# Another order of the pieces in a step of layers 2 and 4

**Trace summary.** How to read it: one execution, slowest core, us unless ns; L and a number is a source line. 1 busy time by engine, 2 the same in 40 slices (tenths; PEclk the granted TensorE clock), 3 DMA queues, 4 the chain that set the end, 5 groups by cost and what they waited for, 6 DMA issues and landing times.

```text
span 4254.6 us, 77191 instructions
## 1 busy us (share of the span) xinstructions
PE 3543.6 (83%) x29188; PEld 2591.0 (61%) x29188; DVE 2860.6 (67%) x5577; ACT 1899.6 (45%) x2979; POOL 1367.3 (32%) x1549
## 2 busy tenths in 40 slices
PE   3777777777777699999969999999999997999998
PEld 1444444444444477777747777777777775777776
DVE  5888878888785456556546666666666663777775
ACT  1334343343344255555524444444444443666665
POOL 7676766767663212112110101010101101222221
PEclk7898888988888799999979999999999998999999
DMA  2111111111110322222221111111111101222221
GB/s 74 33 40 35 35 38 33 41 35 36 38 31 17 96 68 64 65 67 64 61 68 34 39 32 40 31 42 31 40 31 40 30 26 35 73 75 73 71 75 50
DMA packets 367969, 203.00 MB, mean 48 GB/s; under 512 B 26736, under 2 KB 366832, under 8 KB 367216
## 3 DMA queue, kind: packets, MB, share of 16 engines
q1 hardware_dynamic: 345072, 181.29, 15.4%
q10 hardware_dynamic: 22528, 16.79, 1.4%
HBM read 28.10 MB, written 16.78 MB: 11 GB/s over the span
## 4 chain that ended last, share of the span: by engine, by line
PE 60%; DVE 24%; ACT 6%; issue 5%; DMA 1%; SPq 1%; ACTq 0%; DVEq 0%; POOL 0%
PE ring L468 42%; PE pOZ L468 9%; DVE nm L1003 8%; PE pY L468 7%; PE ring L568 2%; ACT prob L771 2%; DVE xb L1054 2%; ACT g L815 2%; DVE res L926 1%; DVE acc L1054 1%; DMA x<-xres 1%; DVE gs L1095 1%; DVE shared L1015 1%; DVE nmT L1010 1%; DVE gl L1096 1%
## 5 line engine op out<-in xcount | busy, mean ns | idle before, releaser
L1003 DVE TENSOR_REDUCE nm<-ring 128x4 f32<-128x1024 f32 (+1 forms) x896 | 1086.4, 1219 | 370.1 <-PE ring L468 356.8
L771 ACT ACTIVATE prob<-ring 128x1024 f32<-128x1024 f32 x896 | 914.1, 1024 | 635.9 <-PE ring L468 627.5
L468 PE MATMUL ring<-KS,QS 126*128 126x256 bf16 x4096 | 625.5, 270 | 199.6 <-DVE nm L1003 171.5
L468 PE MATMUL ring<-QS,KS 128*128 128x256 bf16 (+1 forms) x4096 | 604.6, 264 | 128.2 <-DVE nm L1003 85.7
L468 PEld LDWEIGHTS ring<-KS,QS 126*128 126x128 bf16 x4096 | 371.7, 101 | 388.6 <-DVE nm L1003 225.3
L468 PE MATMUL ring<-xnT,w_even 128*128 128x256 f32 x2304 | 540.1, 385 | 24.6 <-DVE nm L1003 18.3
L468 PEld LDWEIGHTS ring<-QS,KS 128*128 128x128 bf16 x4096 | 365.8, 100 | 246.7 <-issue 98.3
L468 PE MATMUL ring<-constb_sb 128*128 128x256 bf16 x2048 | 481.0, 276 | 38.6 <-DVE nm L1003 26.9
L468 PE MATMUL pOZ<-prob,V 128*32 128x256 f32 (+1 forms) x8192 | 499.8, 368 | 3.6 <-ACT prob L771 3.4
L468 PEld LDWEIGHTS ring<-xnT,w_even 128*128 128x128 f32 x2304 | 427.3, 192 | 87.7 <-DVE nm L1003 27.0
L1215 POOL TENSOR_SCALAR ve<-mv 128x2 f32<-128x2 f32 x128 | 29.2, 228 | 1090.3 <-issue 893.2
(11 more groups left out here) (170 smaller groups left out, 5298.2 us busy)
## 6 DMA issues: line engine op xcount, KB each, us to landing
QS<-parts SPq DMA_DIRECT2D x1152, 64.0 KB
KS<-parts SPq DMA_DIRECT2D x1152, 64.0 KB
xres<-xo SPq DMA_DIRECT2D x96, 128.0 KB, 1.9
x<-xres ACTq DMA_DIRECT2D x96, 128.0 KB, 2.0
x<-x_dram ACTq DMA_DIRECT2D x32, 128.0 KB, 2.1
QS<-nmT SPq DMA_DIRECT2D x256, 8.0 KB, 1.8
out_dram<-xo SPq DMA_DIRECT2D x32, 128.0 KB, 2.0
w_even<-w_dram SPq DMA_DIRECT2D x1, 4038.0 KB, 12.6
```

The lines of the kernel that those rows point to most:

```text
L468: return pe.matmul(out, lhsT, rhs, start=start, stop=stop, skip_group_check=loose)
L771: act.activation(B.prob[:, k % PROBS, :], tile[:, :], ACT.Exp, scale=SCALE).then_inc(done, 1)
L1003: dve.tensor_reduce(B.nm[:, b, h0:h0 + heads], tile[:, :].rearrange("p (h k) -> p h k", k=keys), AX.X, ALU.max, negate=True).then_inc(done, 1)
```

**Timings so far.**

- time, median of 3: 4258.02 us (4254.07 to 4259.0)
- profiled execution: 4256.71 us, span 4254.6 us
- TensorE matmuls busy: 3543.6 us, 83%
- VectorE busy: 2860.6 us, 67%
- ScalarE busy: 1899.6 us, 45%
- GpSimd busy: 1367.3 us, 32%
- chain that ended last: TensorE 60%, VectorE 24%, ScalarE 6%

**Reference program.**

```python
# layer 2 and layer 4, attention: causal, with rotary embedding
q, k = _apply_rotary(q, rope), _apply_rotary(k, rope)
scores = jnp.einsum('bhqd,bhkd->bhqk', q, k) * scale
scores = jnp.where(causal_mask, -jnp.inf, scores)
out = jnp.einsum('bhqk,bhkd->bhqd', jax.nn.softmax(scores, axis=-1), v)
...
# layer 2, feed-forward: hidden size 384, gated with silu
# layer 4, feed-forward: a router reads the last token, the best of 8 experts is chosen
# for the batch, gelu(x @ W1[e]) @ W2[e], scaled by 0.3, and an output projection
```

**Change tried.** In the second and the fourth entry of each list the pieces stand in another order. On TensorE the last value tile V5 comes behind T0 and A2 at the end of the step, M0 comes second in the step, and Y comes behind E0 and M1. ScalarE takes "oz" last, and E0's exponentials ahead of "high"; in layer 4 "hidden" comes ahead of "on". VectorE takes M0 first and the statistics later, and in layer 4 "chosen" comes ahead of M2 and "finish" behind M1. As slots follow the order, several tiles also take other slots. In layer 2 M1 had slot 0 behind O1; now it has slot 0 behind A1.

```diff
@@ ORDER
-    "A0 O0 A1 O1 Y M0 E0 M1 E1 M2 E2 V0 V1 M3 E3 M4 E4 V2 V3 M5 E5 F0 V4 V5 F1 T0 A2",
+    "A0 M0 O0 A1 O1 E0 M1 Y E1 M2 E2 V0 V1 M3 E3 M4 E4 V2 V3 M5 E5 F0 V4 F1 T0 A2 V5",
...
-    "A0 O0 A1 O1 F0 Y M0 R0 E0 M1 E1 M2 E2 V0 V1 M3 E3 M4 E4 V2 V3 M5 E5 F1 V4 V5 T0 A2",
+    "A0 M0 O0 A1 O1 F0 R0 E0 M1 Y E1 M2 E2 V0 V1 M3 E3 M4 E4 V2 V3 M5 E5 F1 V4 T0 A2 V5",
@@ SCALAR_ORDER
-    "load A0 on high E0 E1 middle E2 E3 E4 E5 F0 oz F1 T0",
+    "load A0 on E0 high E1 middle E2 E3 E4 E5 F0 F1 T0 oz",
...
-    "load A0 on F0 hidden high E0 choice E1 middle E2 E3 E4 E5 oz T0",
+    "load A0 hidden on F0 E0 high choice E1 middle E2 E3 E4 E5 T0 oz",
@@ VECTOR_ORDER
-    "stats O0 A1 M0 rest finish M1 M2 M3 M4 M5 F0 F1 T0 A2",
+    "M0 O0 A1 rest stats M1 finish M2 M3 M4 M5 F0 F1 T0 A2",
...
-    "stats O0 A1 finish M0 R0 rest M1 M2 chosen M3 M4 M5 F1 T0 A2",
+    "M0 O0 A1 R0 stats rest M1 finish chosen M2 M3 M4 M5 F1 T0 A2",
```

**Estimate beforehand.** The prediction took TensorE to set the pace, with only its waits able to change: 4258 - 12 (layer 2) + 31 (layer 4) = 4277 us, 8 times in 10 between 4248 and 4298 us.

**After the run.** The edit cost 1.8% of the run time.

The kernel after takes 4334.89 us (median of 4, 4334.54 to 4335.61), the kernel before 4258.51 us beside it. The ratio is 1.018 with a 95% interval from 1.0164 to 1.0196: the change costs 76 us. Its profiled execution has a span of 4332.6 us.

The account below looks back on a forecast made before the run.

Parts of the forecast that it names:

- E0: First score tile's exponentials; in layer 4 "high" now follows their table load (1.28 us) and prob (1.02 us).
- minus 12 us in layer 2: In layer 2 the third exponent tile starts about 0.4 us earlier than before, gaining 12 us in 31 steps.
- plus 31 us in layer 4: In layer 4 later starts of exponent tiles cost 1.0 us a step, 31 us in all.
- That layer 4 loses through VectorE: In layer 4 maxima come late by exponentials ahead of "high" and by "chosen": 1.0 us a step together.
- E3: Exponent tile in layer 4 needing the slot of "chosen", a 1.55 us chain now ahead of maxima: some 0.5 us more.
- The failed step: On TensorE no matmul is added or removed, so only its listed waits can change; transfers were put at nothing.
- three waits of 1.73 us: TensorE's waits in a layer 2 step before the change: 0.74 for nmT, 0.47 for on, 0.52 for nm.
- the slot that A1's rotation frees: In layer 2 M1 now takes the slot that A1's rotation frees (rt, 1.66 us); no wait was given.
- The strongest way to the other side: Layer 4's chain fits behind TensorE's work and layer 2 gains 1 us a step: 4235 us; chance of faster 0.2.

**Why the prediction was right in direction and wrong in size.**

The prediction was slower, 4277 us with a range up to 4298 us, as a sum of minus 12 us in layer 2 and plus 31 us in layer 4. Measured were 4335 us, 76 us more than before instead of 19. The miss of 57 us has three parts by the runs: 28 us that hang on layer 4's transfers, 23 us in layer 2, and about 6 us in layer 4 without the third of its transfers (4306.6 against 4269.4 us with layer 4 put back, 37 us instead of 31).

**Main cause.** In layer 4 the change puts the exponentials of the first score tile (E0), with the table load that they need, ahead of the rounding of queries and keys to bf16 ("high") on ScalarE. At the same time it moves M0, the first tile of scores for the maxima, to the front of the next step on TensorE, and M0 needs what "high" starts, by way of 18 transfers. That lengthens two rounds at once: the one over VectorE's maxima, and the one over the transfer queue, which then sets the step: 21.7 us instead of 20.23 us. With "high" put back ahead of E0 alone, most steps took 20.15 us and the kernel 4284.8 us, 50 us less than the 4334.9 us of the change; with M0 put back alone, 4299.7 us; with all of layer 4 put back, 4269.4 us.

**That layer 4 loses through VectorE: right, and nearly right in size.** The prediction let M1's maxima come late by the exponentials ahead of "high", and M2's by "chosen", 1.0 us a step together. With a third of the transfers left out, so that M0 waits for none, the step of layer 4 was 21.39 us against 20.23 us before, 1.16 us more; E2 and E3 waited 0.87 and 0.56 us. Two smaller waits of TensorE were missed and nearly cancel: before the change 0.42 us for nmT ahead of O0, which vanished, and after it 0.68 us of the router's tile R0 for the rotation of A1, which left the slot that R0 now takes.

On the table load, the Trainium skill, page "ScalarE: Activation LUTs", section "What ACT_TABLE_LOAD costs", gives about 1283 ns for the load and 1380 ns for a drain on top. The trace of the kernel after agrees with the first (1.28 us) and shows no drain on either side: the gelu ends at 3874.39, the load runs from 3874.41 to 3875.69, and E0's exponentials begin at 3875.71.

**The failed step: the sum counted waits on compute engines alone and put the transfers at nothing.** It left out that "high" starts a series of transfers and that the change moves their reader. The SyncE queue needs about 11.9 us to issue 18 of them, 0.66 us apiece. Before, 6.7 us lay between the end of the last issue and M0, of which the landing needs 1.7. The change starts the series 6.6 us later after M0, so the slack of 5.0 us was used up and the round from M0 to M0 became 21.7 us, in some steps more: in 28 steps the mean is 22.1 us, and two take 25.3 us, in which M0 waits 2.2 us and TensorE's granted clock over the 6 us from its start is 0.72 instead of 1.00. With 12 instead of 18 transfers the kernel took 4306.6 us: 28 us of the loss hang on the number of transfers, by issue time or by traffic, about 8 of them in the filling of layer 4's pipeline (98.2 against 90.4 us). Whether fewer transfers would also shorten the fill of the kernel before was not run. The transfers also explain what no engine's list shows: with "chosen" put back behind M2 the kernel took 4337.6 us, no gain, and with 12 transfers the same move went from 4306.6 to 4293.4 us.

**Layer 2: forecast 12 us faster, measured 11 us slower** (4269.4 against 4258.2 us with only layer 2 changed). The prediction let three waits of 1.73 us shrink by 0.4 us a step. The wait for nmT ahead of A0 and the one for "on" ahead of Y did vanish, and the one for nm fell from 0.52 to 0.24 us. But three new ones came, so that the step has 1.61 us of waits. Of these the prediction named the slot that A1's rotation frees, but gave no wait for it. Here are the waits of TensorE in one step of layer 2 after the change:

```profile
1744.03 0.71 PE L468 MATMUL ring<-w_odd,xnT 128*128 128x128 f32 x4 [0.18 <-DVE g L1107]
...
1746.08 0.38 PE L468 MATMUL ring<-constb_sb 128*128 128x256 bf16 x2 [0.40 <-DVE V L936]
...
1751.06 0.39 PE L468 MATMUL ring<-constb_sb 128*128 128x256 bf16 x2 [0.79 <-DVE rt L910]
...
1755.52 0.28 PE L468 MATMUL ring<-constb_sb 128*128 128x256 bf16 x1 [0.24 <-DVE nm L1003]
```

and of VectorE:

```profile
1745.45 0.49 DVE L936 TENSOR_TENSOR V<-ring,w_odd 128x128 f32<-128x128 f32 x2 [0.56 <-PE pOZ L468]
```

The values have two buffers, so VectorE may not write those of the batch two ahead until V5 has read the old ones. V5 now stands behind A2, so VectorE waits for it, and M0, which takes A2's slot, waits for VectorE (0.40). M1 waits 0.79 us for A1's rotation. The step came to 22.94 us instead of 22.79, 0.15 us more and not 0.4 less, some 5 us in 31 steps. The filling of the pipeline cost more: from layer 1's last store to layer 2's first it takes 107.5 us instead of 97.5. No single move was undone in layer 2.

**The fill: not in the sum at all.** M0 near the front of a step waits, in a layer's first steps, for transfers that no earlier work covers, and A1 of the next batches stands behind it. In layer 4 M0 waited once before the change:

```profile
3592.72 0.61 PE L468 MATMUL ring<-constb_sb 128*128 128x256 bf16 x2 [5.24 <-DMA KS<-parts]
```

and twice after it:

```profile
3602.67 0.61 PE L468 MATMUL ring<-constb_sb 128*128 128x256 bf16 x2 [9.47 <-DMA KS<-parts]
3623.90 0.61 PE L468 MATMUL ring<-constb_sb 128*128 128x256 bf16 x2 [3.00 <-DMA KS<-parts]
```

The fill of layer 4 grew from 86.0 to 98.2 us; with M0 put back it was 88.4 us. In layer 2 M0's waits in the fill were 8.39 and 3.48 us after the change and 5.64 us before, which fits the same cause, but M0 was not put back there.

**The strongest way to the other side, 4235 us by layer 4's chain hidden behind matmuls and 1 us a step gained in layer 2, did not come about:** in layer 4 E2 and E3 waited 0.86 and 0.57 us in the steps of the change, and layer 2 gained nothing. By its own terms it should have read 4227 us, 31 us less than 4258.

**What to carry to other kernels.**

When a piece moves in a software pipeline, follow what it starts, through the transfer queue too, to its next reader, and add up the whole round: work, issues, landing, reader. A queue that is idle for some microseconds a step has just that much slack for a later start and an earlier reader together: here 5.0 us, and 6.6 us were asked of it. If a step has two rounds of nearly the same length, taking one wait away shows nothing until the other is shortened as well; and a reader moved to the front of a step can cost again in each layer's fill, here about 10 us in layer 4.

**What the runs showed of the hardware.**

One issue of a 64 KB transfer on the SyncE queue takes 0.61 us in most rows, 0.66 us from one to the next, in the kernel before, where no engine is held up by it, as in the kernel after. 18 of them fill 11.9 us of a 20.2 us step although the core's transfers ran at only 69 to 74 GB/s. The time does not follow the bytes: two 8 KB transfers take 1.21 us to issue, and a 128 KB store 0.52 us. The prediction counted them as free.

The load of ScalarE's exp table does not wait for the tile that its ACTIVATE reads. In the kernel after it starts at 3874.41, 0.02 us behind the gelu, while TensorE's last matmuls for E0's tile start only at 3874.76. So it starts as soon as the instruction ahead of it is done, and its place in the order decides what it holds back: put ahead of "high" it delays that by the full 1.28 us.

In the kernel after, where M0 of layer 4 had waited 2.2 us for transfers, TensorE's granted clock over the next 6 us was 0.72, and M0's first pair of matmuls took 0.61 us in one of the two cases instead of 0.39 us. Between 3889 and 3935 us, where M0 waited 0.60 and 0.18 us, it was 1.00.
